# Attention with experts on one core: at a change of head pair, the next unit's scores are issued before the second half of the transposes

## What was changed

Two edits in PE's program. In `scores`, the first unit of a pair waits for round r = 2 instead of r = 3, and the fifth unit of a pair (s % 16 == 4; `QB` is 4) gets the wait for r = 3. At a change of pair, `scores(b, s)` moves ahead of the transposes c = 1 of unit s-2.

```diff
             def scores(j, s):
                 odd, i = s // NT % 2, s % NT
                 if s % UP == 0:
+                    pe.wait_ge(ring_lo, j * RING + ring_proj(s // UP, 2) + 1)
+                    pe.wait_ge(k_dup, j * (64 * PAIRS) + 64 * (s // UP) + 64)
+                if s % UP == QB:
                     pe.wait_ge(ring_lo, j * RING + ring_proj(s // UP, 3) + 1)
-                    pe.wait_ge(k_dup, j * (64 * PAIRS) + 64 * (s // UP) + 64)
                 if s >= 2:
                     pe.wait_ge(exp_done, j * UNITS + s - 1)
...
                         product_with_v(m, 2)
                         product_with_v(m, 3)
                         inverse_sums(m)
+                        scores(b, s)
                         turn_probs(b, s - 2, 1)
-                        scores(b, s)
```

## What the kernel has to compute

```python
q = _proj(x, Wq, bq).reshape(B, h, d, H * W).transpose(0, 1, 3, 2)   # B=8, h=8, d=64, H*W=1024
k = _proj(x, Wk, bk)...                                              # the same, and v
scores = jnp.einsum('bhnd,bhmd->bhnm', q, k) * scale
attn = jax.nn.softmax(scores, axis=-1)
out = jnp.einsum('bhnm,bhmd->bhnd', attn, v)
return _proj(out, Wo, bo)
...
x = x + attention(_ln_c(x), ...)
t = t + experts(_ln_t(t), ...)     # router, top-k, two matrix products with a gelu, weighted scatter-add
```

## Where the time went without the edit

| what | before |
|---|---|
| median of 3 runs | 3240.09 us (3236.35 to 3242.18) |
| the profiled execution, its own time | 3238.71 us |
| its span, first to last instruction | 3236.9 us |
| mean granted TensorE clock | 0.983 |
| busy share of the span: PE, DVE, ACT, POOL | 94%, 70%, 57%, 34% |
| PE's wait for the low part of r = 3 before the transposes c = 1 | 24.8 us, 24 times |
| DVE's wait for scores before a maximum | 88.7 us, 33 times |

### One profiled run, no edit

The page is one execution under the profiler, slowest core; times in us unless marked ns, Lnnn a source line. Parts: engine busy times, 40 slices in busy tenths (PEclk is TensorE's granted clock), DMA queues, the critical chain, the costliest instruction groups (busy, mean ns, idle before and its releaser), DMA issues. The chain is left out here.

```text
span 3236.9 us, 49715 instructions
## 1 busy us (share of the span) xinstructions
PE 3057.5 (94%) x18114; PEld 2630.2 (81%) x18114; DVE 2279.6 (70%) x3481; ACT 1848.2 (57%) x3353; POOL 1089.6 (34%) x1112
## 2 busy tenths in 40 slices
PE   6999999999999999999999999999927999999998
PEld 4888888888888888887888888888815888888886
DVE  5878688678768876876878688677765555655653
ACT  4776678477657756784776678477612333333332
POOL 1225223313512251242225224322513444444443
PEclk9999999999999999999999999999967999999999
DMA  6123121321221132113222121311123656666664
GB/s 234 37 59 105 64 63 50 111 67 37 92 99 44 56 114 76 37 56 107 68 59 105 63 63 50 111 41 37 60 99 73 152 139 123 148 139 132 134 143 59
DMA packets 121437, 283.59 MB, mean 88 GB/s; under 512 B 22416, under 2 KB 30608, under 8 KB 110480
## 3 DMA queue, kind: packets, MB, share of 16 engines
q1 hardware_dynamic: 92560, 213.72, 19.8%
q0 software_dynamic: 28672, 67.13, 11.7%
HBM read 173.08 MB, written 74.15 MB: 76 GB/s over the span
## 5 line engine op out<-in xcount | busy, mean ns | idle before, releaser
L754 DVE TENSOR_TENSOR PT<-ring,PT 128x512 fp32r<-128x512 f32 x1024 | 676.0, 686 | 160.1 <-ACT PT L503 142.3
L696 DVE TENSOR_REDUCE nmax<-S 128x1 f32<-128x1024 f32 x512 | 619.5, 1210 | 89.1 <-PE S L863 88.7
L503 ACT ACTIVATE PT<-ring 128x512 fp32r<-128x512 f32 x1024 | 582.1, 597 | 170.7 <-PE ring L874 87.1
L906 PE MATMUL O<-PT,V 128*128 128x256 f32 x4096 | 673.1, 289 | 0.0
L874 PE MATMUL ring<-ident,prob 128*128 128x128 f32 x4096 | 613.9, 273 | 37.5 <-DVE qs L689 24.8
L906 PEld LDWEIGHTS O<-PT,V 128*128 128x128 f32 x4096 | 575.5, 189 | 40.0
L494 ACT ACTIVATE prob<-S,nmax 128x1024 f32<-128x1024 f32 x512 | 571.0, 1115 | 56.0 <-DVE nmax L696 56.0
L863 PE MATMUL S<-kd,qs 128*128 128x512 f32 x2048 | 592.0, 413 | 3.4 <-DVE qs L689 2.3
L432 POOL COPY oS<-oHL 64x256 f32<-64x256 f32 x256 | 100.5, 393 | 1304.1 <-ACT oHL L552 1299.0
L874 PEld LDWEIGHTS ring<-ident,prob 128*128 128x128 f32 x4096 | 464.1, 139 | 70.9 <-issue 65.3
L863 PEld LDWEIGHTS S<-kd,qs 128*128 128x128 f32 x2048 | 348.3, 189 | 53.1 <-DVE qs L689 2.7
(11 more groups left out here) (115 smaller groups left out, 3455.4 us busy)
## 6 DMA issues: line engine op xcount, KB each, us to landing
kd<-kd SPq DMA_DIRECT2D x128, 256.0 KB, 3.7
wraw<-w_dram SPq DMA_DIRECT2D x32, 1024.0 KB, 7.1
wqk<-wqk_split SPq DMA_DIRECT2D x24, 1024.0 KB, 4.7
xt<-x_dram SPq DMA_DIRECT2D x16, 1024.0 KB, 7.6
Rs<-rinv_rows SPq DMA_DIRECT2D x56, 256.0 KB, 3.4
PT<-wv_split SPq DMA_DIRECT2D x7, 2048.0 KB, 8.2
oT<-x_dram SPq DMA_DIRECT2D x24, 512.0 KB, 3.3
out_dram<-oT SPq DMA_DIRECT2D x48, 256.0 KB, 8.2
```

The source lines that it names most:

```text
L503: nc.scalar.activation(PT[:, 0, u // 2 % 2, 4 * c:4 * c + 4, u % 2 * P:u % 2 * P + P], ring[:, k % 2, :].rearrange("p (m q) -> p m q", m=4 ...
L696: nc.vector.tensor_reduce(nmax[:, s:s + 1], S[:, s % 2, :], AX.X, ALU.max, negate=True).then_inc(max_done, 1)
L754: nc.vector.tensor_tensor(PT[:, 1, here[0], here[1], here[2]], ring[:, k % 2, :].rearrange("p (m q) -> p m q", m=4), PT[:, 0, here[0], her ...
L906: last_mm = nc.tensor.matmul(O[:, m % 2, 0:QC], V[:, t, head // 2, 2 * (head % 2):2 * (head % 2) + 2, :].rearrange("p h d -> p (h d)"), PT ...
```

## Expected

PE was taken to bound the kernel, busy 1917 of 1955 us in images 1 to 7. Gains of 17.0 + 1.0 + 1.4 = 19.4 us from the median 3240.09 gave 3220.7 us, range 3213 to 3229.

## Timing with the edit

The kernel now needs 0.62% less time.

The changed kernel takes 3219.38 us (median of 4 runs, 3216.83 to 3221.14), the kernel before 3240.0 beside it: ratio 0.9938, 95% interval 0.9926 to 0.9949. In a second set of runs it was 3219.51 against 3238.68, ratio 0.9941 (0.9927 to 0.9954). Forecast were 3220.7 and 19.4 us; measured are 20.6 and 19.2 us.

A forecast was written before the change was run, and what follows sets the result against it.

The forecast's parts named there:

- The gap takes the scores, and the transposes c = 1 do not move: At a pair change, the first unit's scores fill PE's wait for r = 3; 0.3 us of gap is left.
- 1.00 at 17 changes: At 17 of 24 pair changes the third unit's scores start 1.00 us earlier, 17.0 us in total.
- PE's path: PE's own work up to the third unit's scores at a change: 243.53 less 0.90 gives 242.63.
- the chain: DVE's maximum, then ACT's exponentials, releasing the third unit's scores: 1.04 us earlier, so at 242.59.
- 0.14 at 7 changes: At the second change of images 0 to 6, DVE does the variance first; gain 0.14 us each, 1.0 in total.
- `k_dup` loses its cover at no cost, with 0.3 us of slack: At changes, the wait for k's copies no longer lies behind r = 3's; copies land as PE arrives, costing nothing.
- The fifth unit's wait at nothing: The new wait, 32 times, is for a low part finished some 8 us earlier; at most 0.6 us, taken as nothing.
- 1.4 at the start: In the first image, scores of units 0 and 1 precede r = 3's end; first maximum 1.37 us earlier, once.
- The sign of being wrong: A wait for k's copies ahead of the scores past 0.3 us, or third unit's scores staying at 4.16 in 17 places.
- the whole gap counts: Rival: each closed gap at the 24 changes is gained whole, 26.1 us with the start, hence 3214.0; chance 0.08.
- DVE's chain decides everywhere: Rival: something other than scores holds the maximum; all 24 changes gain 0.14, 4.8 us with the start, 3235.3; chance 0.11.
- The late copy: Rival: k's copy holds PE ahead of the scores at changes; with 6.7 us landings 39 us slower, 3279; chance 0.04.

The follow-up runs named there:

- order-only kernel: Against the changed kernel: scores stay ahead of the transposes c = 1, but the first unit keeps the old wait for r = 3; 3235.98 us, ratio 0.9990.
- waits-only kernel: Against the kernel before: old order, with the new waits (r = 2 for the first unit, r = 3 for the fifth); 3237.33 us, ratio 0.9998.

## Review

### Why the prediction was right, point by point

- *The gap takes the scores, and the transposes c = 1 do not move.* Right: they start 0.15 after the low part of r = 3 in both profiles.
- *1.00 at 17 changes.* Measured 4.32 - 3.27 = 1.05. The forecast took PE's path as the later of the two, by 0.04; the traces point to the chain, which was reckoned at 1.04. The exponentials end 0.14 before the third unit's scores at all 24 changes, as they did in the kernel before, where they held PE. In the order-only kernel and with the copies 0.5 later, where PE is late, they end 0.44 to 0.48 before them at the 17. PE's path was a little shorter than reckoned: with the copies 0.5 later the third unit's scores come 3.08 to 3.12 after the transposes c = 1, not 3.16, and a lone unit takes 1.01 (236.64 to 237.65) where 1.93 - 0.90 = 1.03 was taken. The two paths lie so close that the sum does not depend on which is later.
- *0.14 at 7 changes.* Measured 0.16, and that DVE's variance is the hold is shown, not only argued: without it the seven gain 0.89 each, and in the old order it costs nothing that can be told.
- *`k_dup` loses its cover at no cost, with 0.3 us of slack.* Right for this kernel: the scores start 0.94 to 1.05 ahead of the end of the low part of r = 3, up to 0.2 later than PE alone would, and nothing follows from it. But it is the copies, not PE, that now set this start at every change (0.09 after the last landing), so of the 0.3 only 0.1 to 0.2 is left. That this is thin is shown by the copies 0.5 later. The reckoning for late copies, third unit's scores 4.13 behind the first's, was met: 4.07 to 4.12 in the changed order at full clock.
- *The fifth unit's wait at nothing.* It costs nothing that can be told: the waits-only kernel is not slower (0.9998). It does show in the traces: in the first pair of images 1 to 7 the fifth unit's scores start 1.47 behind the transposes ahead of them instead of 1.38, in all six traces of kernels with the new wait and in none of the four without it. PE waits there for the exponentials in any case, and the group behind follows the same transposes after 2.67, as before, so nothing is lost. But 0.02 for a second satisfied semaphore, as reckoned, was too little for this place.
- *1.4 at the start.* Measured 1.26 at the first maximum. The step that was off: I had the scores ready in time, but the copies of k held PE for 0.9 in this profile (0.3 in the second profile of the same kernel). The maximum waits for DVE's own work all the same. From the low part of r = 3 at the start to that of the first change it is 55.78 before, and 55.05 and 54.49 in the two profiles of the changed kernel: so 0.7 of the gain arrived in one and 1.3 in the other. The sign of being wrong, a wait for the copies past 0.3, did appear, but only here, once, and not at the changes.
- *The rivals.* That the whole gap counts (3214.0) lies below all nine runs of the changed kernel; the seven places refute it. The advice of the Trainium skill, "Perfetto Trace Analysis", "Optimization Strategy", to make what blocks the limiting engine start sooner, read as the prediction's rival reads it, holds for the 17 and not for the seven, where the measurement decides. That DVE's chain decides everywhere is refuted by the 17. The late copy exists as a mechanism and turns the sign, but its price was put too low: 39 us slower than before were worked out for copies that take 6.7 us to land (3.0 more than the median), and copies issued 3.2 us later cost 78. Of the difference some 30 are the clock, which the sum took as full, and some 9 that the scores started 2.27 after the low part of r = 3 on average, not the 1.9 of the sum (241.2 - 239.31). Such landings do not occur at the changes: in the trace of before the last copy takes 3.64 to 3.76 at all 24. The rule of the Trainium skill, "TensorE: Matmul & The Clock Gate", Part 2, that matmuls keep program order, agrees with the late copies: the transposes c = 1 start 1.00 behind the scores that waited (1335.02 - 1334.02), and at none of the 24 changes ahead of them.
- *Waits for scores on DVE fall by 16 us.* They fell from 88.7 to 71.7, 17.0, of which 1.3 is the wait at the start.

The median came out 1.3 under the forecast, less than the runs of one kernel lie apart, so the closeness of this one number is in part luck; the terms of the sum are what the traces bear out.

### What to carry to other kernels

When work is moved into a gap, look for the second path to the next meeting point before counting the gap: here a gap of 1.03 us was worth 1.05 where that path had been waiting too, and 0.16 where another engine had hidden work of its own behind the same wait. After such a change look again for what was free before; the 0.9 us of variance, seven times, free under the old order, was then worth 6 to 7 us. A reordering that takes a DMA out from behind another wait should be tried once with that DMA made late, since that tells how much slack it leaves.

### What the runs showed of the hardware

- A stop of PE of about 3.1 us was followed by the 1.2 GHz level at 17 of 24 changes, and stops of 1.03 and about 1.5 us with four transposes between at 12 of 24; the stops of 1.0 us in the kernel before were not, with a granted clock of 1.00 through images 1 to 7.
- The last copy of k lands with little spread: in the changed kernel 3.65 to 3.76 us after its issue at all 24 changes, and the scores that wait for it start, measured from the low part of r = 3, within 0.11 us of each other. At the start of the program the same copies, with two loads of 1 MB issued right behind them, held PE for anything from nothing that shows to 1.15 us, over the six profiles of kernels with the new wait. That the loads are the cause is not shown.
